# One unit per partition in a small feed-forward, and row maxima split on GpSimd: a two-layer transformer kernel

### What is the reference?

```python
# first layer, feed-forward: 64 units, each with a little network of 16 Relu terms of one number
s = einsum('btd,dm->btm', layernorm(h), Win) + bin_            # M = 64
t = relu(s[..., None] * W1 + b1)                               # W1, b1, W2: 64 x 16
g = einsum('btmh,mh->btm', t, W2) + b2
h = h + einsum('btm,md->btd', g, Wout) + bout
# second layer, attention: 16 heads of width 16, quantised q, k and v
shifted = scores - max(scores, axis=-1)
fx = clip(round(shifted * 2**26), -2**31, 2**31 - 1) / 2**26
exps = slope[interval(fx)] * clip(fx, -10, 0) + offset[interval(fx)]   # 12 straight pieces
p = quantise(exps / (sum(exps) + 1e-9));  ctx = p @ quantise(v)
```

### What was edited?

In the setup, W1, b1 and W2 of the feed-forward are loaded with one unit per partition (64 x 16, twice, for the two halves), element by element, from ScalarE's queue, and the masks for spreading and summing are no longer made. The feed-forward takes 1,024 tokens per step, 64 units of the first 512 tokens on the lower half of the partitions and of the second 512 on the upper half. Each of 16 Relu terms is one ScalarE instruction that reads the inputs in PSUM with scale and bias per partition. Four terms are summed with diagonal matmuls on TensorE, twelve with multiply-and-add on VectorE, into the same PSUM tile. The normalisation moves to GpSimd, and the constant part of the output is one bfloat16 row triple that a matmul of ones puts into PSUM ahead of the outputs. In the exponentials, the four instructions of each split move from VectorE to GpSimd, ahead of the staircase of groups 0 and 4 of each batch. The old lines of the feed-forward, which stand above, are left out of this diff, as are the declarations.

```diff
+        @block.scalar
+        def _(act):
+
+            for half in range(2):
+                rows = slice(half * M_UNITS, (half + 1) * M_UNITS)
+                for t, name in ((c.w1u, "W1"), (c.b1u, "b1"), (c.w2u, "W2")):
+                    act.dma_start(t[rows, :], i["L0_ffn_" + name].rearrange("(m i) j -> j m i", i=INNER),
+                                  allow_slow_non_contiguous=True)\
+                        .then_inc(units_in, 16)
+                act.dma_start(c.bin[rows, :], i["L0_ffn_bin_"].rearrange("(p a) -> p a", a=1)).then_inc(units_in, 16)
+            act.dma_start(c.wout_b[M_UNITS:P, :], i["L0_ffn_Wout"]).then_inc(units_in, 16)
+            act.wait_ge(units_in, 16 * 9)
...
-            sp_, on = c.spread[:, :, :], ones[0:M_UNITS, 0:1024].rearrange("p (j q) -> p j q", j=NBLK)
-            pick(sp_, on, ALU.is_ge, 0.0, 0, -INNER, [[P, NBLK], [1, P]])
-            pick(sp_, sp_, ALU.is_ge, 0.0, INNER - 1, INNER, [[-P, NBLK], [-1, P]])
-            wm, on = c.w2m[:, :, :], ones[:, 0:512].rearrange("p (j m) -> p j m", j=NBLK)
-            pick(wm, on, ALU.is_ge, 0.0, 0, 1, [[P, NBLK], [-INNER, M_UNITS]])
-            pick(wm, wm, ALU.is_ge, 0.0, INNER - 1, -1, [[-P, NBLK], [INNER, M_UNITS]])
...
-    STEPS = NB * S // W
+    STEPS = NB * S // (2 * W)
     M = M_UNITS
+    RING, ON_PE = 8, 4
+    ON_DVE = INNER - ON_PE
...
+            link = Link(pool, pool_own)
+            pool.memset(onesb[:, :], 1.0)
+            link(pool.memset(b2b[:, :], 1.0))
+            pool.tensor_scalar(b2b[0:M, :], b2b[0:M, :], c.b2u[:, :], 0.0, ALU.mult, ALU.add).then_inc(b2_set, 1)
+            pool.wait_ge(scaled, 1)
+            for half in range(2 * STEPS):
+
+                need(pool, xT_done, half - 1)
+                for x in range(TW):
+                    t = half * TW + x
+                    ins = pool.tensor_scalar(xn[:, half % 2, x, :], c.h[:, t, :], c.rstd[:, t:t + 1], nmr[:, t:t + 1],
+                                             ALU.mult, ALU.add)
+                ins.then_inc(x_ready, 1)
         @block.vector
         def _(dve):
             link = Link(dve, own)
             rstd_vector(dve, link, c, 1e-5, sqa, sqd, 1)
...
+            link(dve.scalar_tensor_tensor(out=nmr[:, :], in0=c.mean[:, :], scalar=-1.0, in1=c.rstd[:, :],
+                                          op0=ALU.mult, op1=ALU.mult))
+            dve.sem_inc(scaled, 1)
+            link(dve.scalar_tensor_tensor(out=b1s[:, :], in0=c.w1u[:, :], scalar=c.bin[:, 0:1], in1=c.b1u[:, :],
+                                          op0=ALU.mult, op1=ALU.add))
+            for t in range(ON_PE):
+                link(dve.tensor_scalar(diag[:, t, :], c.ident[:, :], c.w2u[:, t:t + 1], None, ALU.mult))
+            dve.sem_inc(scaled, 1)
+
+            link(dve.memset(crow[:, :, :], 0.0))
+            dve.wait_ge(const_done, 1)
+            whole = po[0:M + 1, 0, :]
+            link(dve.tensor_copy(c_hi[:, :], whole))
+            link(dve.tensor_tensor(c_rest[:, :], whole, c_hi[:, :], ALU.subtract))
+            link(dve.tensor_copy(c_mid[:, :], c_rest[:, :]))
+            for x in range(2):
+                dve.tensor_copy(crow[0:1, x, :], c_hi[0:1, :])
+                dve.tensor_copy(crow[32:33, x, :], c_mid[32:33, :])
+                ins = dve.tensor_tensor(crow[64:65, x, :], c_rest[64:65, :], c_mid[64:65, :], ALU.subtract)
+            ins.then_inc(const_set, 1)
+
+            def accumulate(i, n):
+                t = ON_PE + n
+                dve.wait_ge(term_out, i * INNER + t + 1)
+                if n == 0:
+                    dve.wait_ge(diag_done, (i + 1) * ON_PE)
+                    need(dve, o_done, (i - 1) * 2)
+                else:
+                    dve.wait_ge(acc_out, i * ON_DVE + n)
+                acc = pg[i % 2][:, :]
+                dve.scalar_tensor_tensor(out=acc if n < ON_DVE - 1 else g_out[:, i % 2, :],
+                                         in0=term[:, t % RING, :], scalar=c.w2u[:, t:t + 1], in1=acc,
+                                         op0=ALU.mult, op1=ALU.add).then_inc(acc_out, 1)
+
+            def residual(i, half):
+                r = i * 2 + half
+                dve.wait_ge(o_done, r + 1)
+                t = r * TW
+                dve.tensor_tensor(c.h[:, t:t + TW, :], c.h[:, t:t + TW, :], po[:, :, :], ALU.add)\
+                    .then_inc(o_added, 1)
+                dve.wait_ge(o_added, r + 1)
                 for x in range(TW):
...
+                    dve.bn_stats(c.stats[:, t + x, :], c.h[:, t + x, :])
+
+            for i in range(STEPS):
+                if i > 1:
+                    residual(i - 2, 1)
+                for n in range(ON_DVE):
+                    if i > 0 and n == 5:
+                        residual(i - 1, 0)
+                    accumulate(i, n)
+            residual(STEPS - 2, 1)
             for half in range(2):
...
+                residual(STEPS - 1, half)
         @block.scalar
         def _(act):
             root_scalar(act, c, sqa, sqd, 1)
...
+            def x_out(half):
+                act.wait_ge(xT_done, half + 1)
+                need(act, s_done, half // 2)
+                act.activation(xT[:, half % 2], pT[:, :, :], ACT.Copy).then_inc(xT_out, 1)
+
+            def relu(i, t):
+                if t == 0:
+                    act.wait_ge(s_done, i + 1)
+                if t < RING:
+                    need(act, acc_out, i * ON_DVE - RING + t + 1)
+                elif t < RING + ON_PE:
+                    act.wait_ge(diag_done, i * ON_PE + t - RING + 1)
+                else:
+                    act.wait_ge(acc_out, i * ON_DVE + t - RING - ON_PE + 1)
+                act.activation(term[:, t % RING, :], ps[i % 2][:, :], ACT.Relu, bias=b1s[:, t:t + 1],
+                               scale=c.w1u[:, t:t + 1]).then_inc(term_out, 1)
+
+            x_out(0)
+            x_out(1)
+            act.wait_ge(scaled, 2)
+            for i in range(STEPS):
+                for t in range(INNER):
+                    relu(i, t)
+                    if i < STEPS - 1 and t in (2, 10):
+                        x_out(2 * i + 2 + t // 8)
         @block.tensor
         def _(pe):
...
+            def turn_x(half):
+                pe.wait_ge(x_ready, half + 1)
+                need(pe, xT_out, half)
                 for x in range(TW):
                     for k in range(KD):
...
+                        ins = pe.transpose(pT[:, k, x * P:(x + 1) * P], xn[:, half % 2, x, k * P:(k + 1) * P],
                                            c.ident[:, :])
                 ins.then_inc(xT_done, 1)
...
+            def inputs(i):
+                pe.wait_ge(xT_out, 2 * i + 2)
+                need(pe, term_out, (i - 1) * INNER)
                 for k in range(KD):
...
+                    for half in range(2):
+                        ins = pe.matmul(ps[i % 2][half * M:(half + 1) * M, :], c.win[:, k, :], xT[:, half, k, :],
+                                        start=(k == 0), stop=(k == KD - 1), skip_group_check=True)
                 ins.then_inc(s_done, 1)
...
+            def scaled_terms(i, n):
+                pe.wait_ge(term_out, i * INNER + n + 1)
+                if n == 0:
+                    need(pe, acc_out, (i - 1) * ON_DVE)
+                pe.matmul(pg[i % 2][:, :], diag[:, n, :], term[:, n % RING, :], start=(n == 0), stop=(n == ON_PE - 1))\
+                    .then_inc(diag_done, 1)
+
+            def outputs(i, half):
+                if half == 0:
+                    pe.wait_ge(acc_out, (i + 1) * ON_DVE)
+                need(pe, o_added, i * 2 + half)
+                rows = slice(half * M, (half + 1) * M)
+                wout = c.wout if half == 0 else c.wout_b
+                for x in range(0, TW, 2):
+                    pe.matmul(po[:, x:x + 2, :], onesb[:, :], crow[:, :, :], start=True, stop=False,
+                              skip_group_check=True)
                 for x in range(TW):
...
+                    ins = pe.matmul(po[:, x, :], g_out[rows, i % 2, x * P:(x + 1) * P], wout[rows, :], start=False,
+                                    stop=True, skip_group_check=True)
                 ins.then_inc(o_done, 1)
...
+            turn_x(0)
+            turn_x(1)
+            inputs(0)
+            pe.wait_ge(b2_set, 1)
+            pe.matmul(po[:, 0, :], b2b[:, :], c.wout[:, :], start=True, stop=True).then_inc(const_done, 1)
+            pe.wait_ge(scaled, 2)
+            pe.wait_ge(const_set, 1)
+            for i in range(STEPS):
+                if i < STEPS - 1:
+                    turn_x(2 * i + 2)
+                for n in range(ON_PE):
+                    scaled_terms(i, n)
+                if i > 0:
+                    outputs(i - 1, 0)
+                if i < STEPS - 1:
+                    turn_x(2 * i + 3)
+                    inputs(i + 1)
+                if i > 0:
+                    outputs(i - 1, 1)
+            for half in range(2):
+                outputs(STEPS - 1, half)
...
+            def max_parts(n, half):
+
```

(164 more changed lines are left out.)

13 lines of the change are left out of this document (removed).

### What does the profiler show before the change?

How to read it: one execution, slowest core, us unless ns; L and a number is a source line. 1 busy time by engine, 2 the same in 40 slices (tenths; PEclk the granted TensorE clock), 3 DMA queues, 4 the chain that set the end, 5 groups by cost and what they waited for, 6 DMA issues and landing times. The chain is left out here.

```text
span 2178.9 us, 34450 instructions
## 1 busy us (share of the span) xinstructions
PE 1473.2 (68%) x9560; PEld 880.6 (40%) x9561; DVE 1405.8 (65%) x2225; ACT 1036.3 (48%) x1460; POOL 602.2 (28%) x700
## 2 busy tenths in 40 slices
PE   0785888886993600588888888825554451999990
PEld 0673555552331400233333333202222351999990
DVE  6654555653336996699999999848887756222223
ACT  0352444452442733388888887826665210333330
POOL 6101444440000043255455455510002205000005
PEclk9997999997996755699999999955555555999995
DMA  6243332210000014455555555389994222111105
GB/s 225 65 123 109 89 87 85 85 56 0 0 0 0 0 58 147 124 177 184 185 175 184 178 184 178 154 306 316 316 319 173 90 89 80 36 36 36 37 30 159
DMA packets 239873, 265.72 MB, mean 122 GB/s; under 512 B 25138, under 2 KB 199923, under 8 KB 239827
## 3 DMA queue, kind: packets, MB, share of 16 engines
q1 hardware_dynamic: 230514, 238.55, 32.9%
q0 software_dynamic: 6480, 17.70, 2.6%
q10 hardware_dynamic: 2832, 8.95, 1.1%
HBM read 152.65 MB, written 111.80 MB: 121 GB/s over the span
## 5 line engine op out<-in xcount | busy, mean ns | idle before, releaser
L1407 POOL TENSOR_SCALAR stair<-group 128x1024 f16<-128x1024 int16 x256 | 267.5, 1045 | 265.0 <-ACT group L1426 256.9
L1573 PE MATMUL pA<-k_st,q_st 96*128 96x256 bf16 x488 | 96.6, 280 | 144.0 <-DVEq L1484 129.1
L1815 ACT ACTIVATE pb<-pi 128x1024 bf16<-128x1024 int16 x128 | 135.2, 1057 | 110.9 <-DVE pi L1789 107.6
L1789 DVE TENSOR_TENSOR pi<-ex,pr 128x1024 int16<-128x1024 f32 x128 | 154.9, 1219 | 46.9 <-DMA ex<-ex_dram 20.3
L1488 DVE TENSOR_REDUCE nmax<-pA 128x2 f32<-128x512 f32 x244 | 166.2, 681 | 21.9 <-PE pA L1573 21.9
L1592 PE MATMUL pT<-stair,eye 128*128 128x512 f16 x512 | 132.8, 382 | 57.8 <-DVE ex L1522 30.7
L1431 ACT ACTIVATE power<-pT,cols 128x1024 f32<-128x1024 f32 x128 | 142.0, 1109 | 55.9 <-PE pT L1592 54.6
L550 POOL TENSOR_SCALAR_AFFINE_SELECT prob<-prob 128x512 f32<-128x512 f32 x192 | 115.7, 634 | 187.3 <-ACT prob L710 187.3
L1514 DVE SCALAR_TENSOR_TENSOR pT<-fixed,pT 128x1024 f32<-128x1024 int32 x128 | 155.7, 1216 | 9.8 <-PE pT L1599 7.5
L1522 DVE SCALAR_TENSOR_TENSOR ex<-pT,power 128x1024 f32<-128x1024 f32 x128 | 154.9, 1210 | 0.3
L2293 PEld LDWEIGHTS ph<-xT,w_now 128*128 128x128 f32 x1248 | 148.3, 195 | 3.6 <-DVE w_now L2219 0.9
(11 more groups left out here) (324 smaller groups left out, 3066.1 us busy)
## 6 DMA issues: line engine op xcount, KB each, us to landing
ex_dram<-ex SPq DMA_DIRECT2D x128, 512.0 KB, 2.8
ex<-ex_dram SPq DMA_DIRECT2D x128, 512.0 KB, 4.8
qk_dram<-parts SPq DMA_DIRECT2D x32, 768.0 KB, 4.2
q_st<-qk_dram SPq DMA_DIRECT2D x384, 64.0 KB, 2.5
k_st<-qk_dram SPq DMA_DIRECT2D x384, 64.0 KB, 2.4
ew<-in_L_ffn_W ACTq DMA_DIRECT2D x8, 1024.0 KB, 18.7
ew<-in_L_ffn_W SPq DMA_DIRECT2D x8, 1024.0 KB, 8.8
sorted_x<-zero SPq DMA_DIRECT2D x39, 128.0 KB, 3.4
```

The source lines that it names most:

```text
L1407: ins = pool.tensor_scalar(stair[:, k, x, :], group[:, k, :], 250 / 3, off, ALU.mult, ALU.add)
L1573: ins = pe.matmul(slot[:, j * S:(j + 1) * S], q_st[par][0:ONES, h, j * P:(j + 1) * P], k_st[par][0:ONES, h, :], start=True, stop=True, ski ...
L1789: dve.tensor_tensor(pi[:, g % 2], ex[:, g % RING], pr[g % 2][:, :].unsqueeze(1).broadcast_to([P, 2, 512]), ALU.mult)\
L1815: act.activation(pb[:, g % 2], pi[:, g % 2], ACT.Copy).then_inc(cast, 1)
```

### What were the times without the change?

| what | measured before |
|---|---|
| median of three runs | 2181.22 us |
| profiled execution, its span | 2180.53 us, 2178.9 us |
| busy over the span | PE 68%, DVE 65%, ACT 48%, POOL 28% |
| mean granted TensorE clock | 0.832 of full |
| setup, until the next stage begins | 0 to 57.2 us |
| feed-forward of the first layer | 507.0 to 668.6 us; first Relu 523.9, last 661.2 |
| its step at the full clock | one of eight rounds of spread, Relu and sum 1.64 us; two matmuls of 512 float columns in a sum 1.01 us |
| its statistics on VectorE | four of 128x256 in 1.41 us |
| 830 to 1320 us (exponentials) | busy PE 367.05, DVE 442.70, ACT 364.06, POOL 236.57 us of 490; clock 0.92 |
| first cast of a split of maxima on VectorE | 175 ns, 29 times from 770 to 1350 us |

### What was predicted before the run?

The prediction took TensorE to limit the old feed-forward and VectorE the second attention. From 2181 us it took 60 us and 34 us, with nothing for the setup, to reach 2087 us, between 2062 and 2122 us.

### Did it help?

Run time went down by 4.2%.

The changed kernel takes 2091.53 us (median of four runs, 2088.32 to 2096.77) against 2182.27 us before, a ratio of 0.9583 with a 95% interval of 0.9565 to 0.9602: 90.7 us faster. The profiled execution took 2096.77 us, with a span of 2095.1 us, 83.8 us shorter than the span before.

The account below looks back on a forecast made before the run.

Parts of the forecast that it names:

- 60 us in the feed-forward: Feed-forward of the first layer: the new layout takes 101 us of the stage's 161.6 us, so 60 us are saved.
- 34 us in the exponentials: Second attention: moving the splits from VectorE to GpSimd saves 34 us of the 56 us they cost VectorE.
- The step of 16.5 us: New feed-forward: 1,024 tokens take 16.5 us where 34.4 us were needed, with TensorE busy near 15 us.
- 684 ns for a sum of 512 floats: New feed-forward: each of VectorE's twelve sums per 1,024 tokens costs 684 ns, within 13.5 us of VectorE work.
- three balanced engines: New feed-forward, per 1,024 tokens: TensorE near 15 us, ScalarE 14.5 us and VectorE 13.5 us, handing over to each other.
- a start of 23 us: Start of the new feed-forward: 23 us instead of 17 us, at the half clock and with the constant row in the way.
- 12 us of serial outputs: End of the new feed-forward: serial outputs take 12 us of the stage's 101 us.
- a split at 1.77 us: Second attention: each of 32 splits costs VectorE 1.77 us, 56 us in all.
- a part for late staircases: Second attention: GpSimd gives the staircase up to 1 us late, twice per batch, so only 34 of 56 us count.
- The 4-byte loads: Setup: they cost 2 us at most likely, and the dropped selects give about 2 us back, so nothing in sum.
- The rival: TensorE stays at half clock, 28 us per 1,024 tokens; staircases 3 us late at 32 splits: 2,205 us; slower had chance 0.03.

### Why was the prediction right, and which steps of it were not?

The forecast was 2087 us, between 2062 and 2122 us, and the kernel takes 2091.5 us, 90.7 us less than before. The forecast summed two gains, 60 us in the feed-forward and 34 us in the exponentials. The trace shows 66.7 us and 23.8 us. One term was 6.7 us too small and the other 10.2 us too large. That they nearly cancel is luck: the sum is better than its parts.

**Main cause: TensorE was the limit of the old feed-forward, and the new layout takes the work from it.** Before, TensorE was busy 16.77 of 17 us; of each of eight rounds per step, 1.64 us, two spreading matmuls and one float sum took all. With one unit per partition nothing is spread: the Relu reads its input in PSUM, and 12 of 16 sums went to VectorE. 1,024 tokens take 15.0 us instead of 35.7 us, and the stage 95.7 us instead of 162.4 us. (The old outputs start at 561.26, 579.09 and 596.93 us, so a step of 512 tokens took 17.8 us. The forecast had 17.2 us, the way from the first Relu to the last divided by eight, which is less than eight whole steps; its saving did not rest on this.) With the splits of the maxima put back on VectorE and only the new feed-forward kept, the kernel took 2115.5 us, so about 67 us of the 90.7 us come from there. That TensorE was the limit is shown by leaving out one of the two spreading matmuls in the old kernel: the stage lost 14.0 us. It would have lost 20 us if nothing else had been near; the path over ScalarE was close behind. What the parts of the new feed-forward are worth one by one, the normalisation on GpSimd or the constant row, was not run.

**The step of 16.5 us was really 15.0 us, and VectorE set it.** This is the term of the feed-forward that was most off. The forecast had TensorE as the fullest engine with near 15 us, VectorE with 13.5 us, and 1.5 us of waits between them, as TensorE works in order. The third and fourth steps show VectorE with no idle time at all. The forecast took 684 ns for a sum of 512 floats on VectorE. One takes 0.75 us and starts 0.86 us after the one before: each adds to the tile that the last one wrote, and the code makes it wait for that one. In the third step the 12 sums take 9.9 us and the two residuals (additions to `h`, with statistics) 2.57 us each, 15.0 us together. TensorE's inputs were counted at 3.5 us per 1,024 tokens, where the trace shows 1.94 us (below), so that its own work is about 13 us. With two more sums on VectorE the third and fourth steps grew by 1.7 and 2.1 us; with two fewer they went from 15.0 us to 15.0 and 14.2 us, and the stage stayed at 95.6 us. So "three balanced engines" held in the main: VectorE is the limit, and handing two of its sums to TensorE gives nothing over the stage.

**Start and end of the stage.** The forecast had a start of 23 us and 12 us of serial outputs. The first step's last sum ends 36.0 us after the stage begins, which leaves 21 us for the start. From the end of the last sum at 589.15 us it is 15.6 us to the next stage, 3.6 us more than forecast. Together with three steps of 44.1 us that is the 95.7 us. The outputs at the end follow each other one by one, at half the clock:

```profile
590.42 1.01 PE L975 MATMUL po<-crow,onesb 65*128 65x512 bf16 x2 [3.72 <-DVE h L894]
591.36 3.78 PE L978 MATMUL po<-wout,g_out 64*128 64x256 f32 x8
596.46 1.03 PE L975 MATMUL po<-crow,onesb 65*128 65x512 bf16 x2 [1.31 <-DVE h L894]
597.42 3.78 PE L978 MATMUL po<-wout_b,g_out 64*128 64x256 f32 x8
```

The eight instructions of an output take 3.78 us here and 1.99 us at 546.8 us, at the full clock: 1.8 us more in each of two outputs, which is what the forecast's 12 us lacked. From 574 to 589 us the granted clock was 0.57 in the mean, so at half for all but some 2 us. It fell at about 576 us (1.00 from 575 to 576 us, 0.56 in the next), after TensorE had waited 2.30 us, until 575.39 us, for an addition on VectorE. The Trainium skill (TensorE: Matmul & The Clock Gate, "What's actually happening") describes this clock as one of two levels, with the low one following idleness; by that rule, the trace agrees, as the fall comes behind that wait.

**The exponentials: 43 us were freed, 42 us could be had, 24 us came.** A split is the four small instructions that part eight heads' maxima into three bfloat16 rows. VectorE was the limit here, as forecast: it was busy 482.85 of 510 us over the stage, which lies from 904 to 1412 us. (The window of 830 to 1320 us ahead of the forecast begins 74 us before it.) The forecast priced a split at 1.77 us and all 32 at 56 us on VectorE. That step failed. Thirty of them lie in the stage, with records of 54.7 us in sum, and the busy time of VectorE fell by only 43.4 us: some 11 us of the records lie under those of their neighbours. With no splits anywhere in the loop the staircases spanned 465.9 us, 42 us less than before, which is the real size of the term. The forecast then took off a part for late staircases, and this mechanism was right: GpSimd's split waits until VectorE has the eighth maximum and takes 1.2 us, so the staircases (the instructions `stair`, which TensorE turns next) of two groups per batch come late. In the one looked at, the staircase starts 0.9 us after its input is ready, TensorE waits 0.52 us for it, and VectorE 0.35 us for the scores behind it. Moving each split behind its staircase, with the same instructions, brought the span from 484.2 us to 466.1 us and the kernel to 2072.4 us. So 18 us were lost to the place of the split, where the forecast took off 22 us, of a term that was 14 us too large.

**The setup.** The 4-byte loads were expected to be worth nothing in sum. The stage after the setup begins 0.5 us earlier (56.7 instead of 57.2 us), although 5,855 more packets under 512 B were moved. The first attention starts 3.2 us earlier; the selects that were dropped took 3.5 us of GpSimd in between, but that they are the reason was not tried. That attention, which is unchanged, then takes 5 us longer in the trace of after, with a clock of 0.96 instead of 0.99 over it, so that the feed-forward starts 2.0 us later, at 509.0 us. In five other runs with the new setup it starts between 506.2 and 507.1 us, so this is the spread of the executions. So is the rest behind the last staircase: 770.5 us in this trace, 765.9 to 771.1 us in the runs with changes elsewhere, 766.9 us before.

**The rival.** The way to a slower kernel was TensorE staying at the half clock in the new feed-forward, with staircases 3 us late. The clock was at 1.00 from 544 to 574 us, and mostly at half only before and after, and the staircase looked at was 0.9 us late. The time given for this rival, 2205 us, comes out only if the 56 us of VectorE are taken off the 96 us of late staircases; taken beyond that gain, as the words say, it would be 2262 us.

### What carries over to other kernels?

When an engine that is full for a whole stage only copies data into another layout, choose the layout in which the next engine reads it in place, and price the step by the engine that is then the busiest: here TensorE's 35.7 us became VectorE's 15.0 us. When small work moves to an engine with idle time, its position in that engine's order is worth as much as the move. Put it behind the instruction that others wait for and not ahead of it, above all if it waits for something itself: 18 of 42 us hung on that here. Read the price of small instructions from the fall in busy time (43.4 us here) or from a run without them (42 us), and not from the sum of their durations (54.7 us).

### What did the runs show of the hardware that was not expected?

**Small instructions of VectorE end when GpSimd's does.** In the kernel before, a split instruction with 16 elements per partition took, for example, 0.17 us or 0.56 us or 0.98 us. Two pairs of its timeline, from 1002 and 1015 us on, show a pattern:

```profile
1002.28 2.15 POOL L1407 TENSOR_SCALAR stair<-group 128x1024 f16<-128x1024 int16 x2 [0.98 <-ACT group L1426]
1002.37 0.98 DVE L1508 TENSOR_TENSOR nparts<-nrest,nparts 128x16 bf16<-128x16 f32 x1
...
1015.51 2.15 POOL L1407 TENSOR_SCALAR stair<-group 128x1024 f16<-128x1024 int16 x2 [1.13 <-ACT group L1426]
1016.02 0.56 DVE L1499 TENSOR_TENSOR nrest<-nmax,nparts 128x16 f32<-128x16 f32 x1
```

Each staircase is two instructions of 1.045 us. The first of them ends at 1003.33 us and at 1016.56 us, and the VectorE instructions end at 1003.35 us and 1016.58 us: they end 0.02 us after it. It is so throughout: of the 128 split instructions, the 73 that started beside a running staircase ended 0.02 or 0.03 us after the end of one of its two instructions, and the other 55 took 0.16 to 0.18 us. The Trainium skill (SBUF — State Buffer, "Terms") has a pair of read and write ports for which the two engines compete, and which one of them holds for a whole instruction; by that rule, the trace agrees. It was not tried on its own. At 0.17 us each the 120 instructions in the stage would have records of some 20 us instead of 54.7 us (an estimate from these durations), so by this reading most of what VectorE was rid of was waiting and not work. On GpSimd they took 0.20 to 0.22 us each. The sums of the new feed-forward, with one operand in PSUM, kept their pace of 0.86 us while GpSimd normalised (eleven in 9.34 us from 534.88 us on).

**Matmuls into two halves of the partitions run together.** The matmuls of the feed-forward's inputs have 64 outputs each, half of the 128 that its transposes have. Before, the four instructions of 512 tokens kept TensorE busy for 1.88 us. Now there are eight, in turn for the lower and the upper 64 partitions of the result. Before:

```profile
534.81 1.88 PE L954 MATMUL ps<-xT,win 128*64 128x512 f32 x4
```

After:

```profile
550.92 1.94 PE L957 MATMUL ps<-xT,win 128*64 128x512 f32 x8 [1.11 <-ACT xT L918]
```

Twice the work took the same time. The Trainium skill (TensorE: Matmul & The Clock Gate, "Part 3: Packing small matmuls") says that small matmuls at different places of the array run at the same time; by that rule, the trace agrees.
